# Graph layer with a 5120 x 5120 adjacency: row order of panels 0 to 2, TensorE at work before x, and smaller parameter loads

**Profiler page.** One profiled execution on the slowest core, in us unless ns is written; L12 is line 12 of the kernel. 1 busy time (PEld: TensorE's weight loads), 2 busy tenths in 40 slices (PEclk: granted clock), 3 DMA queues, 4 the chain that ended last, 5 costly groups with the idle time before them and its releaser, 6 DMA issues.

```text
span 408.1 us, 12003 instructions
## 1 busy us (share of the span) xinstructions
PE 372.8 (91%) x5624; PEld 217.1 (53%) x5624; DVE 262.0 (64%) x282; ACT 90.2 (22%) x230; POOL 17.4 (4%) x25
## 2 busy tenths in 40 slices
PE   0899959998999999999999999999999999999930
PEld 0556624575645665564565556456556645645430
DVE  3858998701990795299089439809925971991266
ACT  3581410140050015006001400600320060051130
POOL 4000000083000000000000000000000000000000
PEclk9999989999999999999999999999999999999995
DMA  5999992089948993993899499399769929900012
GB/s 176 385 386 387 387 386 100 2 305 386 387 163 301 386 346 115 390 387 146 312 387 335 145 389 386 119 368 387 276 215 387 386 85 393 381 17 3 2 53 77
DMA packets 56053, 108.40 MB, mean 266 GB/s; under 512 B 2138, under 2 KB 4762, under 8 KB 56004
## 3 DMA queue, kind: packets, MB, share of 16 engines
q1 hardware_dynamic: 55504, 107.49, 72.2%
q0 software_dynamic: 192, 0.13, 0.1%
q10 hardware_dynamic: 308, 0.02, 0.0%
HBM read 106.32 MB, written 1.31 MB: 264 GB/s over the span
## 4 chain that ended last, share of the span: by engine, by line
PE 83%; DVE 11%; ACT 2%; DMA 2%; issue 1%; SPq 0%; DVEq 0%
PE bank L476 39%; PE bank L484 34%; PE bank L490 8%; DVE nat L360 6%; DMA x_sb<-in_x 2%; ACT h_sb L252 1%; PE bank L461 1%; DVE e_sb L352 1%; PE bank L448 1%; DVE nat L419 1%; DVE nat L414 1%; DVE nat L424 1%; DVE ssq L410 1%; PE bank L577 0%; PE bank L586 0%
## 5 line engine op out<-in xcount | busy, mean ns | idle before, releaser
L360 DVE STREAM_TRANSPOSE nat<-nat 128x2048 f32<-128x2048 f32 x100 | 221.7, 2276 | 106.6 <-PE bank L476 106.6
L476 PE MATMUL bank<-nat,e_sb 128*64 128x256 f32 x1600 | 178.7, 383 | 0.0
L484 PE MATMUL bank<-nat,g_rep 32*64 32x512 f32 x2560 | 158.6, 594 | 5.7 <-DVE nat L360 4.4
L476 PEld LDWEIGHTS bank<-nat,e_sb 128*64 128x64 f32 x1600 | 113.9, 138 | 65.8 <-issue 10.1
L281 ACT COPY g_rep<-g_turn 32x256 f32<-32x256 f32 x160 | 64.4, 402 | 269.6 <-DVE g_turn L366 266.0
L484 PEld LDWEIGHTS bank<-nat,g_rep 32*64 32x64 f32 x2560 | 60.7, 133 | 59.9 <-issue 50.4
L490 PE MATMUL bank<-nat,g_rep 32*64 32x256 f32 x1280 | 51.9, 375 | 0.5 <-DVE nat L360 0.5
L490 PEld LDWEIGHTS bank<-nat,g_rep 32*64 32x64 f32 x1280 | 30.8, 132 | 30.5 <-issue 28.0
L410 DVE TENSOR_REDUCE ssq<-nat 128x8 f32<-128x512 f32 x5 | 3.4, 682 | 18.7 <-ACT nat L294 18.7
L448 PE MATMUL bank<-ident,h_sb 128*128 128x128 f32 x20 | 4.4, 347 | 10.8 <-ACT h_sb L252 10.7
L252 ACT ACTIVATE h_sb<-x_sb,nb,rs 128x64 f32<-128x64 f32 x40 | 13.9, 430 | 0.0
(11 more groups left out here) (35 smaller groups left out, 41.5 us busy)
## 6 DMA issues: line engine op xcount, KB each, us to landing
nat<-in_adj SPq DMA_DIRECT2D x100, 1024.0 KB, 14.2
result<-nat SPq DMA_DIRECT2D x5, 256.0 KB, 2.1
x_sb<-in_x SPq DMA_DIRECT2D x2, 512.0 KB, 8.2
x_sb<-in_x SPq DMA_DIRECT2D x2, 128.0 KB, 4.7
wts<-in_L_gnn_W_u POOLq DMA_DIRECT2D x2, 16.0 KB, 6.3
wts<-in_L_gnn_W_i POOLq DMA_DIRECT2D x2, 16.0 KB, 7.0
gam<-in_L_gnn_ln_gamma POOLq DMA_DIRECT2D x1, 32.0 KB, 5.7
bet<-in_L_gnn_ln_beta POOLq DMA_DIRECT2D x1, 32.0 KB, 6.6
```

Of the source, the lines that this page charges most:

```text
L360: nc.vector.transpose(a, a).then_inc(turned, 1)
L476: i = nc.tensor.matmul(acc1[k % 2][half(c), :], e_sb[:, t, :], nat[:, k % 2, t, WH * c:WH * (c + 1)], start=(k < 2 and t == 0), stop=(g == ...
L484: return nc.tensor.matmul(h_main[q][half(c), :], g_rep[quad(q), k % 2, i, :], a, start=(k == 0 and i == 0), stop=(k == last and i == BLOCK ...
```

**Starting point.**

- time, median of 3: 410.47 us (410.24 to 411.9)
- profiled execution: time: 409.91 us
- profiled execution: span: 408.1 us
- TensorE matmuls busy: 372.8 us (91%)
- VectorE busy: 262.0 us (64%)
- ScalarE busy: 90.2 us (22%)
- HBM read: 106.32 MB, 264 GB/s over the span
- mean granted TensorE clock: 0.981

**Computes.**

```python
h = relu(layernorm(x))                                      # 5120 x 64
u = par_u[0] * par_u[1] * (diag_u[:, None] * h[:2048] @ W_u) + h[:2048]
i = par_i[0] * par_i[1] * (diag_i[:, None] * h[2048:] @ W_i) + h[2048:]
e = concatenate([u, i])
g = adj.T @ e
o = adj @ g
out = x + layernorm(o) * ln_gamma + ln_beta + h
```

**Patch.** Panels 0 and 1 now also take groups 0 and 1 (the rows of the `lo_step`s) last, in loads, gathers and turns; panel 2 did so before. The x batches are taken in the order of tiles 8, 12, 16, 24, 32, 0, and x is loaded in that order in five loads. TensorE runs eight matmuls on a tile of ones before its first wait. par is broadcast to ten partitions instead of 128, and its product is applied to diag before diag's transpose rather than after. The order of batches, gathers and turns in TensorE's and VectorE's queues is rewritten; `main_step(0, 0)` waits for eight turns of panel 0 instead of ten, and one gather of panel 1 stands ahead of it instead of four.

```diff
-PRE_GROUPS = [4, 4, 8, 8, 8, 8]
-X_LOADS = [1, 2, 4, 6]
+PRE = [(8, 4), (12, 4), (16, 8), (24, 8), (32, 8), (0, 8)]
+X_LOADS = [(8, 4), (12, 4), (16, 16), (32, 8), (0, 8)]
+WARM = 8
...
-        hT1 = nat[:, 1, tiles - 2:tiles, :].rearrange("p b (t a) -> p b t a", a=P)
+        hT1 = nat[:, 1, LO - 2:LO, :].rearrange("p b (t a) -> p b t a", a=P)
+        ones = nat[:, 1, LO - 3, 0:WH]
-        par = sb("par", [P, 2, 2])
-        parp = sb("parp", [P, 2])
+        par = sb("par", [groups, 2])
+        parp = sb("parp", [groups, 1])
...
-            return rest + first if k == 2 else first + rest
+            return rest + first if k <= 2 else first + rest
...
-            act.dma_start(par[:, 0, :], par_u.partition_broadcast(P)).then_inc(par_in, 16)
-            act.dma_start(par[:, 1, :], par_i.partition_broadcast(P)).then_inc(par_in, 16)
             act.dma_start(diag[0:users_at, :], ...)
             act.dma_start(diag[users_at:groups, :], ...)
+            act.dma_start(par[0:users_at, :], par_u.partition_broadcast(users_at)).then_inc(par_in, 16)
+            act.dma_start(par[users_at:groups, :], par_i.partition_broadcast(groups - users_at)).then_inc(par_in, 16)
...
+            def pre_diag():      # VectorE, after pre_scale(0)
+                dve.wait_ge(par_in, 16 * 2)
+                nc.vector.tensor_tensor(parp[:], par[:, 0:1], par[:, 1:2], ALU.mult).then_inc(parp_ok, 1)
+                dve.wait_ge(parp_ok, 1)
+                dve.wait_ge(diag_in, 16 * 2)
+                nc.vector.tensor_scalar(diag[:], diag[:], parp[:, 0:1], None, ALU.mult).then_inc(diag_ok, 1)
...
+            first = order(0)
+            turn(0, first[0])
             pre_e(3)
-            turn(0, 0)
+            turn(0, first[1])
             pre_e(4)
-            turn(0, 1)
-            turn(0, 2)
+            turn(0, first[2])
             pre_e(5)
-            for g in range(3, 6):
+            for g in first[3:-2]:
                 turn(0, g)
             turn_g(0)
-            for g in range(6, groups):
+            for g in first[-2:]:
                 turn(0, g)
             for k in range(1, panels):
-                at = groups - 1 if k == 1 else 7
+                at = 8 if k == 1 else 7
...
             def lo_step(k, r):
-                    pe.wait_ge(turned, groups * (k + 1) if k == 2 else groups * k + LO // GROUP)
+                    pe.wait_ge(turned, groups * (k + 1) if k <= 2 else groups * k + LO // GROUP)
...
             def main_step(k, s):
-                    pe.wait_ge(turned, groups * (k + 1))
+                    pe.wait_ge(turned, groups * (k + 1) if k else groups - LO // GROUP)
...
+            pe.wait_ge(ones_ok, 1)
+            for _ in range(WARM):
+                nc.tensor.matmul(bank[3][:, WH:W], ones[:, 0:P], ones, start=True, stop=True)
             pe.wait_ge(ident_ok, 1)
             pre_transpose(0)
-            pre_coef()
             pre_weights(0)
+            pre_coef()
             pre_transpose(1)
             pre_weights(1)
-            pre_gather(0)
             pre_transpose(2)
-            pre_gather(1)
             pre_weights(2)
+            first = order(0)
+            gather(0, first[0])
             pre_transpose(3)
             pre_weights(3)
-            pe.wait_ge(e_ok, 3)
-            gather(0, 2)
+            gather(0, first[1])
             pre_transpose(4)
-            gather(0, 3)
             pre_weights(4)
-            pe.wait_ge(e_ok, 4)
-            gather(0, 4)
+            pe.wait_ge(e_ok, 3)
+            gather(0, first[2])
+            gather(0, first[3])
             pre_transpose(5)
-            gather(0, 5)
             pre_weights(5)
-            pre_gather(4)
-            pre_gather(5)
-            for g in range(4):
-                gather(1, g)
+            for g in first[4:6]:
+                gather(0, g)
+            pe.wait_ge(e_ok, 5)
+            for g in first[6:8]:
+                gather(0, g)
+            pe.wait_ge(e_ok, 6)
+            for g in first[8:]:
+                gather(0, g)
+            gather(1, order(1)[0])
             for s in range(0, 8):
                 main_step(0, s)
-            for g in range(4, 7):
+            for g in order(1)[1:4]:
                 gather(1, g)
             for s in range(8, 12):
                 main_step(0, s)
-            for g in range(7, groups):
+            for g in order(1)[4:]:
                 gather(1, g)
```

More of the change, by code:

```diff
@@ L36, in gnn_kernel @@
     groups = tiles // GROUP
-    assert d == HALF and tiles == LO + 2 * MAIN and sum(PRE_GROUPS) == tiles and panels % 2 == 0
-    pre_at = [sum(PRE_GROUPS[:g]) for g in range(len(PRE_GROUPS) + 1)]
+    assert d == HALF and tiles == LO + 2 * MAIN and sum(size for _, size in PRE) == tiles and panels % 2 == 0
     users_at = user_tiles // GROUP
-    assert user_tiles in pre_at and all(a % GROUP == 0 for a in pre_at)
-    n_pre = len(PRE_GROUPS)
+    assert all(a >= user_tiles or a + size <= user_tiles for a, size in PRE)
+    n_pre = len(PRE)
     last = panels - 1
@@ L114, in gnn_kernel @@
         loaded = [[sem(f"loaded{b}_{g}") for g in range(groups)] for b in range(2)]
+        ones_ok = sem("ones_ok")
         diag_in = sem("diag_in")
+        diag_ok = sem("diag_ok")
         wts_in = sem("wts_in")
@@ L175, in x_load @@
             def x_load(i):
-                a, b = pre_at[X_LOADS[i - 1] if i else 0], pre_at[X_LOADS[i]]
-                sp.dma_start(x_sb[:, a:b, :].rearrange("p (s u) c -> p s u c", u=SUB),
-                             x_v[:, a // SUB:b // SUB]).then_inc(x_in[i], 16)
+                t, size = X_LOADS[i]
+                sp.dma_start(x_sb[:, t:t + size, :].rearrange("p (s u) c -> p s u c", u=SUB),
+                             x_v[:, t // SUB:(t + size) // SUB]).then_inc(x_in[i], 16)
             def load(k, g):
@@ L186, in _ @@
                 x_load(i)
-            for g in range(groups):
+            for g in order(0):
                 load(0, g)
-            for g in range(groups):
-                if g == groups - 1:
+            for g in order(1):
+                if g == order(1)[-1]:
                     sp.wait_ge(e_ok, n_pre)
@@ L245, in pre_sd @@
                 act.wait_ge(var1_ok, g + 1)
-                nc.scalar.activation(sd1[:, pre_at[g]:pre_at[g + 1]], mv1[:, pre_at[g]:pre_at[g + 1], 1], ACT.Sqrt,
+                t, size = PRE[g]
+                nc.scalar.activation(sd1[:, t:t + size], mv1[:, t:t + size, 1], ACT.Sqrt,
                                      bias=eps[:, 0:1]).then_inc(sd1_ok, 1)
@@ L250, in pre_relu @@
                 act.wait_ge(nb1_ok, g + 1)
-                for t in range(pre_at[g], pre_at[g + 1]):
+                for t in range(PRE[g][0], sum(PRE[g])):
                     i = nc.scalar.activation(h_sb[:, t, :], x_sb[:, t, :], ACT.Relu, bias=nb1[:, t:t + 1],
@@ L259, in pre_copy @@
                     act.wait_ge(hw_done, g - 1)
-                nc.scalar.copy(hT1[:, g % 2, 0:PRE_GROUPS[g] // 2, :],
-                               hT1_ps[g % 2][:, 0:PRE_GROUPS[g] // 2, :]).then_inc(hT1_ok, 1)
+                nc.scalar.copy(hT1[:, g % 2, 0:PRE[g][1] // 2, :],
+                               hT1_ps[g % 2][:, 0:PRE[g][1] // 2, :]).then_inc(hT1_ok, 1)
             pre_sd(0)
@@ L320, in pre_stats @@
             def pre_stats(g):
-                dve.wait_ge(x_in[sum(g >= end for end in X_LOADS)], 16)
-                for t in range(pre_at[g], pre_at[g + 1]):
+                tiles_of = range(PRE[g][0], sum(PRE[g]))
+                dve.wait_ge(x_in[[tiles_of[0] in range(t, t + size) for t, size in X_LOADS].index(True)], 16)
+                for t in tiles_of:
                     step(nc.vector.bn_stats(st1[:, t, :], x_sb[:, t, :]))
                 dve.wait_ge(step1, steps[0])
-                for t in range(pre_at[g], pre_at[g + 1]):
+                for t in tiles_of:
                     i = nc.vector.bn_aggr(mv1[:, t, :], st1[:, t, :])
@@ L329, in pre_scale @@
             def pre_scale(g):
-                at = slice(pre_at[g], pre_at[g + 1])
+                at = slice(PRE[g][0], sum(PRE[g]))
                 dve.wait_ge(sd1_ok, g + 1)
@@ L335, in pre_scale @@
                                                op0=ALU.mult, op1=ALU.mult).then_inc(nb1_ok, 1)
+            def pre_diag():
[4 more added lines that the diff above has]
+                nc.vector.tensor_scalar(diag[:], diag[:], parp[:, 0:1], None, ALU.mult).then_inc(diag_ok, 1)
             def pre_coef():
-                dve.wait_ge(par_in, 16 * 2)
-                nc.vector.tensor_tensor(parp[:], par[:, :, 0], par[:, :, 1], ALU.mult).then_inc(parp_ok, 1)
-                dve.wait_ge(parp_ok, 1)
                 dve.wait_ge(coef_done, 1)
-                for side, at in ((0, slice(0, users_at)), (1, slice(users_at, groups))):
-                    nc.vector.tensor_scalar(coef[:, :, at], coef_ps[:, :, at], parp[:, side:side + 1], None,
-                                            ALU.mult).then_inc(coef_ok, 1)
```

(52 more changed lines are left out.)

**Estimate beforehand.** TensorE was taken to bound the kernel nearly everywhere, so gains come from its idle or slow time. Front, earlier x and shorter stall were together put at 1.5 to 3.5 us less: 408.0 us, range 404.5 to 411.3.

**Outcome.** New time over old: 1.0054, so slower.

| | before | changed |
|---|---|---|
| time, median of 20 runs | 410.58 us (408.55 to 412.38) | 413.11 us (409.8 to 415.35) |
| ratio to before | 1 | 1.0054, 95% interval 1.0033 to 1.0075 |
| profiled execution: time | 409.91 us | 411.82 us |
| profiled execution: span | 408.1 us | 410.0 us |
| TensorE matmuls busy | 372.8 us | 377.1 us |

The change makes the kernel slower, by 0.54% or 2.2 us (410.58 x 0.0054).

A forecast was written before the change was run, and what follows sets the result against it.

The forecast's parts named there:

- Eight turns instead of ten for the first main step: Start of panel 0's second half, where TensorE waits 4.4 us: it will need only eight VectorE block transposes.
- g spread two turns later: Front: spreading of g follows eight transposes instead of six; with an unchanged front turn_g moves from 45.9 to 50.2 us.
- a break-even start at 50.1 us: Panel 0's second half must start by 50.1 us, not 55.4, as three gathers (5.3 us) no longer precede it.
- A start at 50.4 us: Panel 0's second half: new order and warm TensorE bring its start to 50.4 us, against 53.8 with an unchanged front.
- the rival that was named: Front: TensorE cools, first gather stays slow (1.8 us return), x no earlier, start past 52 us: about 412.5 us; no own chance.
- together: 1.5 to 3.5 us less: Whole kernel: the summed gain from the front and the stall; panel 1's and later panels' loads move little.
- x landing 1 to 2 us earlier: Front: second small x load, 6.4 us before, may land some 1 to 2 us earlier without par's many tiny packets.
- a shorter stall with less slow running behind it: Start of panel 0's second half: a shorter stall should also cost less slow running behind it; no separate size given.
- The estimate of turn_g: Front: the new order and the warm TensorE bring turn_g to about 46.7 us, against 50.2 with an unchanged front.
- The constant was counted on to warm the first gather: Front: a warm TensorE helps give time back; the first gather took 3.6 us against 1.8 us later.

**Why the prediction was wrong.**

The kernel was forecast at 408.0 us and takes 413.1, 0.54% slower than before.

**Main cause.** The reordering cost as much as it won, and the half clock that should have gone stayed. In the ten-panel traces the last batch's e updates began 4.4 us earlier than before, and the two turns that now stand before turn_g took 4.4 us, so turn_g did not move (45.9 us in both). In the kernels run over two panels only, the lead was 3.6 us, and the changed one took 128.34 us against 126.45: 1.9 us slower, about the whole measured loss. What kept the lead from being larger was TensorE at half clock among the first batches. The constant kept it busy until 7 us; then came pieces of 0.4 to 1.1 us with waits of 0.5 to 2.0 us between them, and the granted clock was 0.73 from 10 to 15 us, 0.50 from 15 to 20 and 0.75 from 20 to 25 (changed kernel over two panels). So the third batch's weights took 1.97 us instead of 1.11 and the first gather 3.61 instead of 1.88. With 17 matmuls that nobody reads in the waits of the first three batches the clock stayed at 1.00 there, the first main step came at 47.9 us instead of 50.9, and the two-panel kernel took 125.99 us instead of 128.34. This shows what the half clock costs the changed kernel, and that without it the kernel is no longer slower than the one before. It does not show that half clock makes the difference between the two: the kernel before ran its first gather at half pace as well (3.6 us), and what it would gain by the same filling was not measured.

**What held.** Eight turns instead of ten for the first main step, g spread two turns later, and a break-even start at 50.1 us: right. A start at 50.4 us was estimated; 49.8 us was measured in the ten-panel trace and 50.9 in the two-panel one. Of the rival that was named, with a time of 412.5 us, one part came true: TensorE cooled between the constant and the scattered work, and the first gather stayed slow. Its other two parts did not: x landed earlier, and these starts were not past 52 us.

**The step that failed.** The sum "together: 1.5 to 3.5 us less" stood beside an estimated start that was itself 0.3 us later than break-even. What should turn it into a gain was x landing 1 to 2 us earlier and a shorter stall with less slow running behind it. Even if both are added in full, with the 1.5 us that the eight steps of the kernel before ran over their full-clock time, that makes 0.7 to 3.2 us. Neither came in full.
- x did land earlier, by more than forecast: the second small load's tiles were taken up at 3.8 us instead of 7.6, and the e updates of the second batch began at 13.2 us instead of 17.0. But at the last batch's e updates the whole lead, x included, was 4.4 us (33.3 us against 37.7), and 3.6 us over two panels. The estimate of turn_g, 46.7 us instead of 50.2 with an unchanged front, had already spent 3.5 us of it. So the earlier x left 0.1 to 0.9 us on top of that estimate, not 1 to 2: most of it was counted twice.
- The stall did not shorten: 4.4 us in both kernels' ten-panel traces. Fewer gathers before it brought TensorE there sooner, and the eight copies of g (0.43 us each from start to start) set the new start.
- The slow running behind it did not shrink: the first eight main steps took 8.6 to 9.9 us in the traces of the changed kernel and its variants with nothing filled, and 8.5 to 8.8 in those of the kernel before, 7.1 at full clock. Filling the stall brought 1.4 us in the changed kernel and 0.75 us in the kernel before (both over two panels, by the medians), so this half clock is 0.6 us of the 1.9 us loss by the medians and 1.3 of 2.0 us by the ratios.
- The constant was counted on to warm the first gather. Without it the changed kernel took 413.0 us against 413.1. Its work ended at 7.2 us, and the granted clock fell only after 10 us, among the batches' waits.

The Trainium skill, "TensorE: Matmul & The Clock Gate", section "HAM oscillation — how this bites in real kernels", describes a kernel whose TensorE waits for DMA again and again between short pieces of work and starts each piece at the half rate. Here the waits were mostly for ScalarE and lasted 0.5 to 2.0 us, and the trace agrees in the outcome: 0.50 was granted from 15 to 20 us. The same page, section "Terms", puts the penalty at the throttled time times the share of the clock taken away. By that, an estimate: the clock of 0.67 over 50 to 60 us in the two-panel trace means 6.6 us at half, of which 0.9 us was still stall, and half of the other 5.7 us is 2.9 us. The trace agrees: the eight main steps took 9.94 us instead of the 7.05 of later panels.

**What stays open.** The two-panel kernels hold 1.9 us of the loss; panels 2 to 9 may hold the rest. The ten-panel trace of the changed kernel waited 2.2 us for loads, 1.5 us of it at the end of panel 6, where the kernel before shows no such wait. With the last two loads of each later panel halved, the changed kernel took 411.6 us and the kernel before 411.0, and the intervals of these two overlap with each other, and each with that of its kernel at full loads. That the smaller par transfers brought x earlier was not tried alone. Neither the ten-panel changed kernel nor the kernel before was run with the batches' waits filled, so their times are not known. The new queue order also made TensorE wait six times, 4.8 us in all, for ScalarE's copies between a batch's transposes and weights, against two times and 1.7 us before; what that costs by itself was not measured.

**What to carry to other kernels.**

Warm-up work ahead of a phase was lost here because the phase itself was a row of short pieces and waits: look at the granted clock inside such a phase and fill the waits there. A lead won at the front must be followed to the next point where an engine's fixed queue meets it; here two reordered turns took all of it. And compute the break-even time of a reordering, then add each gain once.

**What the runs showed of the hardware.**

- The granted clock has to be read with the pace. In the kernel before it reads 1.00 from 10 to 20 us, yet the first gather took 3.6 us where later ones take 1.9, and the eight weights matmuls of the first batch took 1.12 us where the changed kernel, behind its constant, took 0.66. TensorE was at half pace from its first matmul; the clock record does not show it. The row for 15 to 20 us:

```profile
15.00:20.00 5.00, 5.00 (x28) 2.90 (x26) 4.74 (x41) 2.34 (x8) 0.00 (x0) 1.00 1.05 386
```

- Mean clocks of kernels that differ in the front therefore don't compare: without the constant the changed kernel shows 0.973 in its profiled run and is as slow as with it (0.954 to 0.967 in 19 of 20 runs).
- Run by run the time of the kernel before follows its mean clock, roughly: 408.2 us at 0.985 and 0.986, 413.3 and 413.2 us at 0.968 and 0.971.
- The two small x loads (128 KB) landed in 4.7 us (median of two) before and in 2.2 us in the changed kernel, where 268 tiny parameter packets fewer are moved on ScalarE's queue (308 and 40). Neither the row order nor the constant made this: with the rows back in the old order the two loads landed in 2.4 us, and without the constant in 2.2 us, while three more traces of the kernel before and its variants show 3.8 to 4.4 us. The page's row for the changed kernel (part 6):

```profile
x_sb<-in_x SPq DMA_DIRECT2D x2, 128.0 KB, 2.2
```
